# Linear attention with a token-shift FFN on eight cores: xr's and x's low halves earlier in VectorE's queue, the rounding of the next x earlier in ScalarE's

## The diff under test

Three reorderings; no instruction is added or taken away, and every semaphore and wait stays with its instruction. On VectorE, rest_xr(i-2) (xr_lo = xr - xr_hi) moves ahead of normalise(i-1, 1), and rest_x(i+1) (xT_lo, from PSUM and xT_hi) moves ahead of normal2(i-1); ahead of the loop rest_x(2) moves ahead of residual1(0). On ScalarE, round_x(i+1) moves ahead of copy_sums(2i); four of the small v_pair copies move with it.

```diff
 ScalarE, ahead of the loop
             copy_sums(2)
-            values_for_pairs(1, (0, 1))
+            values_for_pairs(1, (0,))
             round_x(2)
-            values_for_pairs(1, (2,))
+            values_for_pairs(1, (1, 2))
             copy_sums(3)
 ScalarE, in the loop
                 half_sigmoid(i - 2)
-                values_for_pairs(i, (0, 1))
-                copy_sums(TILES * i)
+                values_for_pairs(i, (0,))
                 if i + 1 < MACROS:
+                    values_for_pairs(i, (1,))
                     round_x(i + 1)
-                values_for_pairs(i, (2, 3) if i == LAST else (2,))
+                    copy_sums(TILES * i)
+                    values_for_pairs(i, (2,))
+                else:
+                    copy_sums(TILES * i)
+                    values_for_pairs(i, (1, 2, 3))
                 keep_x2T(i - 1)
 VectorE, ahead of the loop
             keep_f(FV)
+            rest_x(2)
             residual1(0)
             statistics2(0)
-            rest_x(2)
             normal2(0)
 VectorE, in the loop
                 feature_map(i, q_exp, q_relu, phi_q, q_raw_ready, (q_par_ready,), phi_q_ready)
+                rest_xr(i - 2)
                 normalise(i - 1, 1)
                 if i + 1 < MACROS:
                     statistics1(i + 1)
-                rest_xr(i - 2)
                 feature_map(i, k_exp, k_relu, phi_k, k_raw_ready, (pe_ktok,), phi_k_ready)
 ...
                 mask_scores(i, 0)
-                normal2(i - 1)
                 if i + 1 < MACROS:
                     rest_x(i + 1)
+                normal2(i - 1)
                 mask_scores(i, 1)
```

## What the kernel has to compute

```python
x = x + attention(layernorm(x)); x = x + ffn(layernorm(x))

# attention: 16 heads of 16, causal, linear
phi_q, phi_k = elu(x @ W_q.T) + 1, elu(x @ W_k.T) + 1
y = (phi_q @ prefix_state + tril(phi_q @ phi_k.T) @ v) / clip(denominator, 1e-6)
attention = y @ W_o.T

# ffn: x_prev is x shifted by one token
xr = mu_r * x + (1 - mu_r) * x_prev
xk = mu_k * x + (1 - mu_k) * x_prev
ffn = sigmoid(xr @ W_r.T) * (square(relu(xk @ W_k.T)) @ W_v.T)
```

## Where the time went without the edit

| what | before |
|---|---|
| time, median of 3 | 172.25 us (172.17 to 172.41) |
| profiled execution: its own time | 171.98 us |
| its span on the slowest core | 170.3 us (cores 169.5 to 170.3) |
| PE / DVE / ACT / POOL busy | 92% / 81% / 70% / 37% of the span |
| granted TensorE clock | 0.997 to 1.000 on all cores |
| TensorE's waits for xr_lo | 2.9 us in total, 4 times |
| TensorE's wait for xT_lo, longest | 1.3 us |
| VectorE: den of tile 1 in the pass i = 4 | starts at 101.34 us, after 1.23 us idle; yn ends at 102.25 |
| VectorE: den of tile 1 in the pass i = 2 | starts at 44.37 us, no idle time ahead of it; yn ends at 45.28 |
| VectorE: den of tile 1 in the pass i = 7 | starts at 139.27 us, after 1.21 us idle; yn ends at 140.19 |

### One profiled run, no edit

The page is one execution under the profiler, slowest core; times in us unless marked ns, Lnnn a source line. Parts: engine busy times, 40 slices in busy tenths (PEclk is TensorE's granted clock), DMA queues, the critical chain, the costliest instruction groups (busy, mean ns, idle before and its releaser), DMA issues.

```text
span 170.3 us, 7412 instructions; the slowest of 8 cores (169.5 to 170.3 us)
## 1 busy us (share of the span) xinstructions
PE 157.0 (92%) x3140; PEld 141.1 (83%) x3140; DVE 137.2 (81%) x367; ACT 118.9 (70%) x300; POOL 62.9 (37%) x76
## 2 busy tenths in 40 slices
PE   5999889978999998999899998999899999989892
PEld 5998778767898897989798997989798999878691
DVE  6589969697999769898689769798789766899853
ACT  8655946857597776977697876968687778943350
POOL 5598364432513263134514262134605250320200
PEclk9999999999999999999999999999999999999999
DMA  4882000020000000210013000300010000101011
GB/s 126 237 247 71 4 4 4 6 65 0 4 0 4 8 2 2 92 39 4 0 34 99 4 0 4 123 6 4 0 62 9 4 0 4 65 4 64 0 64 63
DMA packets 6849, 6.51 MB, mean 38 GB/s; under 512 B 928, under 2 KB 6816, under 8 KB 6816
## 3 DMA queue, kind: packets, MB, share of 16 engines
q1 hardware_dynamic: 6816, 6.03, 11.6%
HBM read 3.93 MB, written 2.10 MB: 35 GB/s over the span
## 4 chain that ended last, share of the span: by engine, by line
PE 72%; DVE 16%; issue 5%; ACT 5%; POOL 1%; POOLq 0%; DVEq 0%; ACTq 0%
PE bank L1114 18%; PE bank L1123 13%; PE bank_scores L1218 6%; PE bank_y L1123 5%; PE bank_y L1254 4%; PE bank_y L1242 4%; PE bank_kv L1197 4%; PE bank_kv L1144 3%; PE bank L1153 3%; PE bank L1285 2%; DVE stats L764 2%; PE bank L1181 2%; DVE xr_lo L905 2%; DVE yn L839 1%; PE bank L1131 1%
## 5 line engine op out<-in xcount | busy, mean ns | idle before, releaser
L521 ACT ACTIVATE v_pair<-bank 32x128 f32<-32x128 f32 x120 | 32.7, 272 | 2.7
L357 POOL TENSOR_TENSOR rstd<-ve,minus_half 128x2 f32<-128x2 f32 x15 | 12.3, 823 | 45.5 <-DVE ve L773 45.4
L364 POOL TENSOR_TENSOR q_par<-phi_q,par_mask 128x1024 f32<-128x1024 f32 x8 | 15.5, 1941 | 12.8 <-DVE phi_q L801 12.0
L514 ACT ACTIVATE v_state<-bank 32x512 f32<-32x512 f32 (+3 forms) x32 | 16.2, 580 | 2.2 <-PE bank L1123 2.1
L387 POOL TENSOR_TENSOR state<-kv_run,pair_mask 128x544 f32<-128x544 f32 x15 | 17.2, 1146 | 1.2
L383 POOL TENSOR_TENSOR kv_run<-kv_raw,kv_run 128x136 f32<-128x136 f32 x13 | 6.9, 530 | 25.9 <-ACT kv_raw L501 20.8
L1114 PE MATMUL bank<-xT_hi,w_hi 128*128 128x256 f32 x64 | 14.4, 305 | 1.4 <-DVE xT_lo L793 1.4
L1218 PE MATMUL bank_scores<-q_par,phi_k 32*32 32x64 f32 x1024 | 13.9, 222 | 0.5 <-issue 0.5
L1218 PEld LDWEIGHTS bank_scores<-q_par,phi_k 32*32 32x32 f32 x1024 | 11.2, 103 | 2.8 <-issue 1.0
L1114 PE MATMUL bank<-xT_hi,w_lo 128*128 128x256 f32 x64 | 12.8, 281 | 0.0
L1114 PE MATMUL bank<-xT_lo,w_hi 128*128 128x256 f32 x64 | 12.7, 280 | 0.0
(11 more groups left out here) (195 smaller groups left out, 448.1 us busy)
## 6 DMA issues: line engine op xcount, KB each, us to landing
x_sb<-in_L_attn_x_dram SPq DMA_DIRECT2D x8, 256.0 KB, 3.8
out_dram<-out_sb SPq DMA_DIRECT2D x7, 256.0 KB, 2.2
w_nat<-in_L_attn_W_q_dram SPq DMA_DIRECT2D x1, 256.0 KB, 3.8
w_nat<-in_L_attn_W_k_dram SPq DMA_DIRECT2D x1, 256.0 KB, 6.1
w_nat<-in_L_attn_W_v_dram SPq DMA_DIRECT2D x1, 256.0 KB, 7.2
w_nat<-in_L_attn_W_o_dram SPq DMA_DIRECT2D x1, 256.0 KB, 7.6
w_nat<-in_L_ffn_W_r_dram SPq DMA_DIRECT2D x1, 256.0 KB, 7.8
w_nat<-in_L_ffn_W_k_dram SPq DMA_DIRECT2D x1, 256.0 KB, 8.0
```

The source lines that it names most:

```text
L357: g.tensor_tensor(out[:, :], ve[:, :], minus_half[:, :], ALU.pow).then_inc(signal, 1)
L364: g.tensor_tensor(q_par[:, m % 2].rearrange("p b g r q -> p (b g) r q"), phi_q[:, :, :].rearrange("p b (g q) -> p (b g) q", q=CHUNK).unsqu ...
L514: a.activation(v_state[rows, m % 2, :, c, :, 0:DH], heads[rows], ACT.Copy).then_inc(v_ready, 1)
L521: a.activation(v_pair[key_rows(slot, c), m % 2, c].rearrange("p t b r s w -> p (t b) r s w")[:, :, :, slot, 0:DH], pairs[c * CHUNK:(c + 1) ...
```

## Measured

Run time went up by 3.4%.

| what | before | after |
|---|---|---|
| time, median | 172.22 us (172.17 to 172.41, 4 runs) | 178.27 us (177.81 to 178.43, 4 runs) |
| ratio to before, 95% interval | | 1.0344 (1.0324 to 1.0365) |
| profiled execution: its own time, span of the slowest core | 171.98, 170.3 us | 178.43, 176.7 us |
| VectorE busy | 137.2 us | 148.9 us |

What follows compares the result with a forecast made beforehand. TensorE, busy 92% of the span, was taken to follow VectorE's queue in the repeated stretch. Terms: -0.7 ahead of the loop, +2.5 first pass, +0.8 middle, +0.7 last = +3.3 us, giving 175.4 us, range 173.2 to 176.2.

Steps and rivals of the forecast that it cites:

- the hold-up: VectorE's xr_lo beside GpSimd's q_par: slowed as phi_k was (1.80 us, otherwise 0.68), ending near 102.6 us.
- a near tie: First pass: xr_hi ends at 44.52 us against q_par's 44.53; turn_y 2.5 us late if GpSimd is first, 0.8 if VectorE.
- the cost of the first pass: First pass of the loop: division waits until 46.9 us instead of 44.4, turn_y comes 2.5 us late; +2.5 us.
- the gain ahead of the loop: Ahead of the loop: queries(2) loses its 1.25 us wait, the later wait for xn2 takes back half; -0.7 us.
- the last pass: Last pass of the loop, where no statistics follow: turn_y comes 0.7 us late; +0.7 us.
- the four middle passes: Four middle macro tiles: the ffn_gate wait of 0.71 us becomes 0.9 at turn_y, turn_x2 late; +0.8 us in all.
- 0.2 us in each middle pass: Middle macro tiles: ScalarE, 0.8 us late, rounds next x late; normal2, behind rest_x, delays turn_x2; about +0.2 us each.
- The way to the other side: If q_par doesn't hold up xr_lo: four waits of about 0.6 us and 0.7 gained against 0.8; some 170.0 us; faster 0.15.

## Looking back

### Why the forecast of slower was right and its size too small

**Main cause.** The kernel went from 172.22 to 178.27 us where 175.4 had been forecast. VectorE's subtraction for xr_lo, moved ahead of the division of y, meets GpSimd's multiplication for q_par, which starts 0.01 to 0.13 us earlier on the eight cores and reads SBUF for 1.9 us. The subtraction takes two SBUF tensors and makes next to no progress until GpSimd ends: 2.32 to 2.43 us instead of 0.69, in all six passes. The division behind it is late, and TensorE waits for its output yn. With GpSimd made to start q_par only behind xr_lo, and nothing else changed, the kernel took 170.00 us instead of 178.27. With the subtraction moved alone and the rest left as before it took 178.40. The Trainium skill, page "SBUF — State Buffer", section "Who interferes with whom", has this as an exclusive lock on a shared port: a VectorE instruction with two SBUF inputs contends with a GpSimd instruction that reads SBUF, and whoever issues first goes first. The trace agrees, 2.40 us behind q_par and 0.69 us ahead of it.

**Seen ahead: the hold-up.** The prediction read it from another instruction of the kernel before, phi_k, which began during a q_par and took 1.80 us instead of 0.68. From that it put xr_lo's end 0.5 us behind q_par's; measured 0.54. In the first pass of the loop (i = 2) it saw a near tie, 44.52 us for xr_lo's input against 44.53 for q_par. Its sum took GpSimd's side without a reason; GpSimd indeed won, by 0.01 to 0.02 us; that this branch came true was in part luck.

**The step that failed: the cost of the first pass, in which the clock of TensorE was put at nothing.** The prediction had turn_y, TensorE's transpose of yn, 2.5 us late in that pass, and stopped there. It didn't ask what an engine does after standing idle for 2.93 us. (In this pass TensorE's order has the product values behind turn_y; in the later ones it stands ahead and fills part of the wait.) On seven of eight cores TensorE then ran at a granted clock of 0.50 (1.2 GHz) for a while, the two products behind turn_y taking 5.04 us on the slowest core instead of 2.87, and the slowest core sets the metric. With twelve idle matmuls put into that wait the clock stayed at 1.00, the late division stayed late, and the time fell from 178.27 to 176.42 us: 1.85 us of the 6.0. With the subtraction put back in that pass alone the kernel took 174.12 us: the pass carries 4.0 to 4.2 us where the forecast had 2.5. The waits of 0.6 to 0.7 us in the later passes brought no lower clock. The Trainium skill, page "TensorE: Matmul & The Clock Gate", section "What's actually happening", has the low clock as the default that activity releases, and names the two levels 1.2 and 2.4 GHz. The trace agrees with both levels: 0.50 and 1.00 of 2.4 GHz.

**Mis-sized: the gain ahead of the loop.** The forecast was 0.7 us, since the next x's low half no longer stood behind the residual. On core 2, the one core that kept its clock, TensorE's turn_x2 (the transpose of the second normalised x, xn2) indeed came 0.58 us earlier, at 37.06 instead of 37.64 us. But VectorE's shift by one token, which follows, then began while GpSimd worked on its state, a multiplication that reads SBUF. It took 0.98 us instead of 0.69. So it looks on the slowest core of the changed kernel:

```profile
37.88 1.29 POOL L387 TENSOR_TENSOR state<-kv_run,pair_mask 128x544 f32<-128x544 f32 x1
...
38.74 0.97 DVE L881 TENSOR_TENSOR shift<-x2T 128x512 f32<-128x512 f32 x1 [0.54 <-ACT x2T L543]
```

On core 2, what was left at VectorE's next step was 0.23 us (39.50 instead of 39.73 us). The shift takes two SBUF inputs as well, and ends 0.54 us behind GpSimd's instruction, as xr_lo does. So this is most likely the same hold-up; no run took it away here. It cost about half of the gain.

**The other terms,** on core 2 (span 169.8 us before, 173.9 after), by the start of ffn_gate, the product that reads xr_lo, in each pass: the first pass stands at +2.28 us where the forecast had +1.8, the difference being the half microsecond above. From there to the pass i = 6 it grows to +2.79, and to +3.98 in the last pass, +4.10 at the end. So the four middle passes cost 0.5 us where the forecast had 0.8, and the last pass 1.2 where it had 0.7. There TensorE waits 0.26 us for xn2 and 0.70 us for yn, and the kernel before waits for neither. Put together, the forecast of 3.3 us, 1.85 for the clock, 0.5 ahead of the loop and 0.3 for the other passes are 5.95 of the 6.05 us measured.

**Near in size, partly wrong in reason: 0.2 us in each middle pass.** Three of the four middle passes cost 0.17 to 0.27 us each, and the first of them gave 0.17 us back. The prediction blamed in part that normal2, which makes xn2, now stands behind rest_x, which makes the next x's low half. With the subtraction moved alone, and normal2 left ahead of rest_x, the middle passes take 19.17 us, the same as the changed kernel's (18.97 before). The two instructions run back to back and turn_x2 needs both, so their order doesn't count. The late division does: counted from q_par, ScalarE rounds y 0.84 us later than before, close to the 0.8 us forecast, and the next x about 0.2 us later. With the subtraction put back in every pass, and rest_x still ahead of normal2, turn_x2's waits of 0.25 us in the middle passes are gone.

**The way to the other side** was put at 170.0 us, should the subtraction not be held up. It was held up; with the overlap taken away by a wait of GpSimd the time was 170.00 us. That the two agree to this digit is luck: on core 2 that kernel is 0.84 us late at ffn_gate of the first pass, where the terms had 0.1, and makes up 2.9 us in the four middle passes, where they had 2.4. And with the subtraction in its old place, the rest of the change is 0.5% faster than the kernel before (171.43 us, ratio 0.9949, 0.9935 to 0.9964).

### What to carry to other kernels

Before a VectorE instruction with two SBUF inputs is moved into an idle gap, look what GpSimd does in that gap: here it was just where GpSimd worked on what VectorE had made (phi_q, for q_par). If the two meet, let a semaphore set who goes first; the long one behind the short one turned 3.4% slower into 1.3% faster here. And when a sum contains one long idle time of TensorE, ask for the clock behind it on every core, and count the slowest.

### What the runs showed of the hardware

- A held-up VectorE instruction counts as busy: VectorE's share went from 81% to 84% with no work added. The mean duration of a group (688 to 2396 ns) shows it, the idle columns don't.
- A lead of 0.01 to 0.13 us was enough to decide who is held up, and it fell the same way each time: on all eight cores and in all six passes GpSimd was first, and xr_lo took 2.32 to 2.43 us.
- The same idle time of TensorE cost the cores different amounts, from nothing (core 2) over 1.2 to 1.5 us to 2.6 us (core 6), although they run the same program and each stood idle for 2.92 to 2.93 us. Which cores keep their clock changes from one execution to the next.
